# One mixer and expert block on Trainium2: the softplus tail on GpSimd, B and C copied by ScalarE, and a new written-out order

**Profiler page.** How to read it: one execution, slowest core, us unless ns; L and a number is a source line. 1 busy time by engine, 2 the same in 40 slices (tenths; PEclk the granted TensorE clock), 3 DMA queues, 4 the chain that set the end, 5 groups by cost and what they waited for, 6 DMA issues and landing times.

```text
span 179.3 us, 2932 instructions
## 1 busy us (share of the span) xinstructions
PE 152.0 (85%) x966; PEld 61.2 (34%) x966; DVE 121.2 (68%) x330; ACT 95.0 (53%) x182; POOL 64.5 (36%) x83
## 2 busy tenths in 40 slices
PE   6930499999899999798899997895889699999960
PEld 2410334445444545343343443232232222223210
DVE  1640087899779899769999988995446973353461
ACT  1600524591662678746857674673474655855430
POOL 7430012000060300146530260652655623588580
PEclk9995589999999999999999999999999999999997
DMA  4604200000000000891000199020693025950004
GB/s 107 165 15 96 83 4 0 0 2 0 4 2 0 4 0 7 212 225 37 0 0 0 35 238 207 5 60 7 175 216 79 0 62 139 218 119 0 4 0 117
DMA packets 8344, 11.84 MB, mean 66 GB/s; under 512 B 3842, under 2 KB 7306, under 8 KB 7306
## 3 DMA queue, kind: packets, MB, share of 16 engines
q1 hardware_dynamic: 7152, 11.05, 26.9%
q10 hardware_dynamic: 1178, 0.61, 1.3%
HBM read 10.48 MB, written 1.18 MB: 65 GB/s over the span
## 4 chain that ended last, share of the span: by engine, by line
PE 63%; DVE 15%; issue 8%; DMA 5%; POOL 3%; ACT 3%; SPq 0%; DVEq 0%; POOLq 0%; ACTq 0%
PE pm L1014 14%; PE pe L1137 7%; PE pe L1124 6%; PE pe L1014 5%; PE pm L1137 4%; PE pm L1124 4%; DMA gates<-cwd 4%; PE pr L1141 3%; DVE tmp L909 3%; PE pm L1024 2%; PE pr L1075 2%; POOL acc L419 1%; DVE lg L671 1%; PE pm L1032 1%; PE pm L991 1%
## 5 line engine op out<-in xcount | busy, mean ns | idle before, releaser
L419 POOL TENSOR_TENSOR acc<-acc,tmp 128x512 f32<-128x512 f32 x27 | 34.3, 1276 | 26.1 <-DVE tmp L909 25.6
L585 ACT ACTIVATE hid<-pe,b1T 128x512 f32<-128x512 f32 x48 | 30.2, 681 | 12.5 <-PE pe L1124 12.3
L1124 PE MATMUL pe<-fst,w 64*128 64x512 f32 x96 | 26.9, 635 | 2.3 <-ACT hid L585 2.3
L909 DVE SCALAR_TENSOR_TENSOR tmp<-pe,b2T,gates 128x512 f32<-128x512 f32 x24 | 17.9, 746 | 13.9 <-PE pe L1137 12.6
L1137 PE MATMUL pe<-hid,w 128*64 128x512 f32 x96 | 25.8, 613 | 1.5 <-DVE tmp L909 1.5
L1014 PE MATMUL pm<-pad,wT 64*128 64x512 f32 x108 | 25.1, 600 | 0.0
L384 POOL TENSOR_TENSOR r<-ve,halves 128x8 f32<-128x8 f32 x4 | 6.6, 1662 | 40.9 <-DVE dtp L624 21.1
L612 DVE SCALAR_TENSOR_TENSOR bcc<-bcp,cw_bc,bcc 128x256 f32<-128x256 f32 x32 | 15.4, 482 | 1.0
L585 ACT ACTIVATE hid<-pm,b1T 128x512 f32<-128x512 f32 x16 | 10.1, 686 | 6.8 <-PE pm L1124 5.3
L1014 PEld LDWEIGHTS pm<-pad,wT 64*128 64x128 f32 x108 | 9.9, 185 | 11.0 <-issue 11.0
L402 POOL TENSOR_TENSOR rg<-ge,halves 128x8 f32<-128x8 f32 x4 | 6.6, 1642 | 18.5 <-DVE ge L863 18.5
(11 more groups left out here) (221 smaller groups left out, 249.6 us busy)
## 6 DMA issues: line engine op xcount, KB each, us to landing
gates<-cwd SPq DMA_DIRECT2D x16, 512.0 KB, 7.3
xin<-in_x_dram SPq DMA_DIRECT2D x7, 128.0 KB, 2.9
out_dram<-acc SPq DMA_DIRECT2D x7, 128.0 KB, 2.8
w<-in_L_ffn_W_dram SPq DMA_DIRECT2D x2, 256.0 KB, 3.4
w<-in_L_ffn_W_dram ACTq DMA_DIRECT2D x1, 256.0 KB, 4.4
xin<-in_x_dram ACTq DMA_DIRECT2D x1, 128.0 KB, 2.7
cwd<-cwS SPq DMA_DIRECT2D x4, 32.0 KB
out_dram<-acc ACTq DMA_DIRECT2D x1, 128.0 KB, 2.5
```

Of the source, the lines that this page charges most:

```text
L419: pool.tensor_tensor(acc[p][:], (x2 if e == 0 else acc)[p][:], tmp[ln][e % 2][:], ALU.add).then_inc(summed[ln].sem, 1)
L585: act.activation(hid[ln][e % 2][:, q, :], expert_banks(g)[q][:], ACT.Gelu, bias=b1T[:, e:e + 1]).then_inc(hid_in[ln].sem, 1)
L909: dve.scalar_tensor_tensor(out=tmp[ln][e % 2][:], in0=expert_banks(g)[2][:], scalar=b2T[:, e:e + 1], in1=gates[p][:, e, :], op0=ALU.add, o ...
L1124: ins = pe.matmul(expert_banks(g)[q][:], w1[half, e, :], fst[p][half, :], start=True, stop=True)
```

**Old kernel.**

- median of 3 runs: 181.52 us (181.01 to 182.63)
- the profiled execution: 181.16 us
- its span, first to last instruction: 179.3 us
- TensorE busy: 152.0 us (85%), 966 matmuls
- VectorE busy: 121.2 us (68%)
- ScalarE busy: 95.0 us (53%), eleven table loads of 1.28 us among it
- GpSimd busy: 64.5 us (36%)
- granted TensorE clock, mean: 0.966

**Reference program.**

```python
zxbcdt = einsum('bhwc,oc->bhwo', ln(x), W_in)              # 64 -> 128 z, 128 x, 16 B, 16 C, 8 dt
dt  = softplus(zxbcdt[..., dt part] + dt_bias)             # 8 heads per pixel
xBC = silu(depthwise_conv3x3(x, B, C) + conv_b)
dA  = -(dt * -exp(A_log))
KV  = einsum('bln,blhd->bhnd', B, x * dA)
y   = einsum('bln,bhnd->blhd', C, KV) + x * D
out = layernorm(y * silu(z)) @ W_out.T
x   = x + out
t   = tokens(x); t = t + sum_e gate_e * (gelu(ln(t) @ W1_e + b1_e) @ W2_e + b2_e)
```

**Change tried.** Three things. From s = u/(u+2) on, the softplus runs on GpSimd, as step `sf1`, in twelve instructions with five coefficients in place of seven; VectorE keeps three instructions (`sf0`). The copy of B and C from their PSUM bank is ScalarE's instead of VectorE's. And the whole table `PLAN` is another one; two lines of its start stand in the diff.

```diff
 PLAN = """
-busy0 busy0 busy0 busy0 busy0 busy0 busy0 busy0 sq0 busy0 tb0 tw0 tap0 busy0 ta0 busy0 busy0 sm0 busy0 se0 busy0
-tr0 tT0 ve0 ini0 sq1 sq2 pw0 wa0 te0 tf0 busy0 dtv0 rx0 sm1 wae0 rb0 wb0 se1 xn0 ex0 sf00 tr1 wbe0 cv00 sq3 ea0
+busy0 busy0 busy0 busy0 busy0 busy0 busy0 busy0 sq0 busy0 tb0 busy0 tw0 tap0 busy0 ta0 busy0 busy0 sm0 busy0 se0
+busy0 tr0 tT0 ini0 ve0 sq1 pw0 wa0 te0 tf0 wb0 rx0 dtv0 rb0 ex0 wae0 sm1 xn0 busy0 se1 sf00 cv00 wbe0 ea0 nm0
...
-        dt_dve, dt_exp = count("dt_dve", 17), count("dt_exp")
+        dt_dve, dt_exp, dt_pool = count("dt_dve", 6), count("dt_exp"), count("dt_pool", 12)
...
+        ATANH = [2.0 * a for a in (1.0000000039388746, 0.33333157967539767, 0.20012426861771102, 0.1398070941680168,
+                                   0.1408732863454966)]
...
+                elif step == "sf1":
+
+                    c, q = dt_pool, dtq[p][:]
+                    pool.wait_ge(dt_dve.sem, dt_dve.at(g, 6))
+                    pool.tensor_tensor(q, dts[p][:], dts[p][:], ALU.mult).then_inc(c.sem, 1)
+                    pool.wait_ge(c.sem, c.at(g, 1))
+                    pool.tensor_tensor(dtq2[p][:], q, q, ALU.mult).then_inc(c.sem, 1)
+                    pool.tensor_scalar(dtp[p][:], q, ATANH[1], ATANH[0], ALU.mult, ALU.add).then_inc(c.sem, 1)
+                    pool.tensor_scalar(dto[p][:], q, ATANH[3], ATANH[2], ALU.mult, ALU.add).then_inc(c.sem, 1)
+                    pool.tensor_scalar(dtm[p][:], dtv[p][:], 0.0, None, ALU.max).then_inc(c.sem, 1)
+                    pool.wait_ge(c.sem, c.at(g, 2))
+                    pool.tensor_scalar(dte[p][:], dtq2[p][:], ATANH[4], None, ALU.mult).then_inc(c.sem, 1)
+                    pool.wait_ge(c.sem, c.at(g, 6))
+                    pool.tensor_tensor(dte[p][:], dte[p][:], dto[p][:], ALU.add).then_inc(c.sem, 1)
...
+                    pool.wait_ge(c.sem, c.at(g, 10))
+                    pool.tensor_tensor(dte[p][:], dte[p][:], dtm[p][:], ALU.add).then_inc(c.sem, 1)
+                    if g == 0:
+                        pool.wait_ge(i_act, ACT_EXPA)
+                    if g > 1:
+                        pool.wait_ge(v_in.sem, v_in.at(g - 2, 2))
+                    pool.wait_ge(c.sem, c.at(g, 11))
+                    pool.tensor_tensor(dA[p][:], dte[p][:], expA[:].unsqueeze(1).broadcast_to([P, NT, NH]),
+                                       ALU.mult).then_inc(c.sem, 1)
...
+                elif step == "bcp":
+                    if g < 2:
+                        act.wait_ge(i_pool, POOL_PAD[g])
+                    else:
+                        act.wait_ge(bc_conv.sem, bc_conv.at(g - 2, TAPS))
+                    act.wait_ge(bc_ps.sem, bc_ps.at(g, 1))
+                    act.activation(bcp[p][:, 1:1 + HH, 1:1 + WW], b2[:, 0:L].rearrange("p (h w) -> p h w", h=HH),
+                                   ACT.Copy).then_inc(bcp_in.sem, 1)
...
-                elif step == "bcp":
-                    if g > 1:
-                        dve.wait_ge(bc_conv.sem, bc_conv.at(g - 2, TAPS))
-                    dve.wait_ge(bc_ps.sem, bc_ps.at(g, 1))
-                    dve.tensor_copy(bcp[p][:, 1:1 + HH, 1:1 + WW],
-                                    b2[:, 0:L].rearrange("p (h w) -> p h w", h=HH)).then_inc(bcp_in.sem, 1)
...
-                    dve.wait_ge(dt_dve.sem, dt_dve.at(g, 17))
+                    dve.wait_ge(dt_pool.sem, dt_pool.at(g, 12))
```

More of the change, by code:

```diff
@@ L24 @@
[L24 to L33, removed]
@@ L163, in metaformer_block @@
         dtp = two("dtp", [P, NT, NH])
+        dtq2 = two("dtq2", [P, NT, NH])
+        dtm = two("dtm", [P, NT, NH])
+        dto = two("dto", [P, NT, NH])
+        dte = two("dte", [P, NT, NH])
         dA = two("dA", [P, NT, NH])
@@ L397, in steps @@
                         pool.memset(rank[:, e:e + 1], float(E - e)).then_inc(i_pool, 1)
+                elif step == "sf1":
[11 more added lines that the diff above has]
+                    pool.tensor_tensor(dte[p][:], dte[p][:], dto[p][:], ALU.add).then_inc(c.sem, 1)
+                    pool.wait_ge(c.sem, c.at(g, 7))
+                    pool.tensor_tensor(dte[p][:], dte[p][:], dtq2[p][:], ALU.mult).then_inc(c.sem, 1)
+                    pool.wait_ge(c.sem, c.at(g, 8))
+                    pool.tensor_tensor(dte[p][:], dte[p][:], dtp[p][:], ALU.add).then_inc(c.sem, 1)
+                    pool.wait_ge(c.sem, c.at(g, 9))
+                    pool.tensor_tensor(dte[p][:], dte[p][:], dts[p][:], ALU.mult).then_inc(c.sem, 1)
+                    pool.wait_ge(c.sem, c.at(g, 10))
[7 more added lines that the diff above has]
+                                       ALU.mult).then_inc(c.sem, 1)
                 elif step == "pwg":
@@ L806, in steps @@
                                              op1=ALU.max).then_inc(dt_dve.sem, 1)
-                elif step == "bcp":
-                    if g > 1:
-                        dve.wait_ge(bc_conv.sem, bc_conv.at(g - 2, TAPS))
-                    dve.wait_ge(bc_ps.sem, bc_ps.at(g, 1))
-                    dve.tensor_copy(bcp[p][:, 1:1 + HH, 1:1 + WW],
-                                    b2[:, 0:L].rearrange("p (h w) -> p h w", h=HH)).then_inc(bcp_in.sem, 1)
                 elif step in ("k0", "k1", "k2"):
                     convolve(int(step[-1]), g)
-                elif step in ("sf0", "sf1"):
-                    softplus(int(step[-1]), g)
+                elif step == "sf0":
+                    dve.wait_ge(dt_exp.sem, dt_exp.at(g, 1))
+                    dve.tensor_scalar(dtd[p][:], dtu[p][:], 2.0, None, ALU.add).then_inc(dt_dve.sem, 1)
+                    dve.wait_ge(dt_dve.sem, dt_dve.at(g, 4))
+                    dve.reciprocal(dtd[p][:], dtd[p][:]).then_inc(dt_dve.sem, 1)
+                    dve.wait_ge(dt_dve.sem, dt_dve.at(g, 5))
+                    dve.tensor_tensor(dts[p][:], dtu[p][:], dtd[p][:], ALU.mult).then_inc(dt_dve.sem, 1)
                 elif step in ("v0", "v1"):
```

26 lines of the change are left out of this document (18 added, 8 removed).

**Outcome.** The edit saved 6.7% of the run time.

| | before | after |
|---|---|---|
| median of 4 runs | 181.86 us (181.01 to 182.63) | 169.42 us (169.21 to 170.57) |
| ratio, 95% interval | 1 | 0.9333 (0.928 to 0.9386) |
| profiled execution, span | 181.16, 179.3 | 170.57, 168.8 |

The change made the kernel 6.7% faster. I had forecast 171.3 us and a range of 167 to 176. The profiled span came out at 168.8 us where the sum said 169.1. So the total stands, but we will see that one of its terms was wrong and was made good by others.

What follows compares the result with a forecast made beforehand. TensorE's order of work bounds the kernel, with one hole from a late image. Span 179.3 - 11.0 + 1.3 + 1.0 - 1.5 = 169.1, plus 1.86 outside the span and 0.3 to the median: 171.3 us, range 167 to 176.

Steps and rivals of the forecast that it cites:

- The hole: Start of kernel: ScalarE's square of group 2 waits 9.7 us for its image; moved, group 0's convolution starts 11.0 us earlier.
- the walk: Step-by-step estimate of the start: group 0's convolution at 13.3 us, group 1's at 28.7, with 9.7 us kept there.
- GpSimd's price: Softplus tail on GpSimd: 0.32 us an operation, 4.7 us a chain of twelve, against 2.8 on VectorE.
- Rival 3: Every small GpSimd operation has a high fixed price; from 0.74 us each the gain is gone, 193 us at 1.0; chance 0.04.
- The shared access: GpSimd's small operations and VectorE's taps hold each other up, so VectorE's saved 3.2 us a group is roughly given back.
- Rival 2: The shared access decides: GpSimd chains of 9.7 us come late by 9.4 instead of 1.0; 175 to 179 us; chance 0.17.
- rival 4: The wait is only renamed: another queue stops for a late transfer, the hole stays; 180 to 182 us; chance 0.04.
- rival 1: The order pays more: most of 6.5 us of gaps filled and VectorE freer, another -4; 167 us; chance 0.2.
- The rooms: Time from quotient to first need of GpSimd's chain: about 9, 7, 5.4 and 8 us for groups 0 to 3.
- +1.0: Lateness booked for group 2's GpSimd chain: 4.7 to 8 us against 5.4 of room, late by 0 to 2.6.
- The new order: Group 1's whole convolution now stands behind group 0's y; 1.3 us of the early gain is given back.
- -1.5: Behind 60 us: group 3's later y fills part of PE's gaps among group 1's experts; between -4 and +1.

Runs made afterwards that it cites:

- run 1: Kernel before with only the squares of groups 2 and 3 placed later in ScalarE's order: 170.80 us, ratio 0.9386.
- run 2: The changed kernel with group 2's square put back directly behind group 1's: 180.35 us, ratio 0.9915.
- run 10: Kernel before, order untouched, with group 2's image loads issued by SP right behind group 1's: 174.71 us, ratio 0.9536.
- run 9: The changed kernel with twelve more unused 128x64 products per group on GpSimd ahead of each chain: 177.55 us, ratio 0.9698.
- run 4: The old code (softplus and copy on VectorE) in the new order: 173.99 us, ratio 0.9554.
- run 7: The changed kernel with the copy of B and C back on VectorE: 169.18 us, ratio 0.9266.
- run 8: The changed kernel with the softplus tail back on VectorE, the copy still on ScalarE: 172.60 us, ratio 0.946.
- run 6: New code in the old order, both squares late, with the quotients and GpSimd chains of groups 2 and 3 earlier: 172.70 us, ratio 0.9449.
- run 11: The changed kernel with SP issuing the second half of a group's gates only after the first landed: 169.59 us, ratio 0.9268.
- run 3: The new code (softplus on GpSimd, copy on ScalarE) in the order of before: 186.94 us, ratio 1.0249.
- run 12: Kernel before with both squares late and only the copy of B and C moved to ScalarE: 172.06 us, ratio 0.9417.

**Why the prediction was right, and where it was not.**

**The hole: right, and shown.** The pow, spread, transposes and convolution came at 9.05, 10.74, 11.42 and 12.97; the walk had 9.53, 11.2, 11.9 and 13.3. The walk to group 1's convolution gave 28.7, the trace 29.06. The granted clock of the stretch is 1.00. Runs 1, 2 and 10 show the cause from three sides: the square moved alone, put back alone, and fed early.

**GpSimd's price: right.** Estimated 0.32 an operation and 4.7 us a chain; measured 0.24 to 0.38 for most (0.44 to 0.46 beside six taps in a row; L414, max against a constant, is dearer: 0.53 in the mean), and chains of 4.8, 4.9, 5.0 and 5.8 us. Rival 3, from 0.74 us an operation on, is out.

**The shared access: wrong.** The step "What VectorE saves, 3.2 a group, is then roughly given back ... I take nothing" rested on L671 beside an add of 1.28 us. That stall exists, but it did not carry over to short operations: no tap above 0.551 where I foretold 0.8, chains under 6 us where I foretold 6 to 9, and 0.8 us for 48 more operations in run 9. Where taps follow in a row the cost fell on GpSimd instead, about 0.12 us an operation (0.44 against 0.32) where I had allowed up to 0.485. VectorE kept 9.8 us of busy time. Of this 2 to 5 us reach the end in the new order (runs 4, 7 and 8), not nothing. Rival 2 is out as well, and rival 4 with the hole's going. Of rival 1 the half "VectorE freer in truth" came, of its filled gaps only the 0.8 us named below.

**The rooms: half wrong.** From the quotient's end to the first need of dA or of a pow behind it the trace gives 9.3, 13.7, 6.2 and 13.1 us; I had walked 9, 7, 5.4 and 8. For groups 1 and 3 the room is 1.6 to 2 times as long, but there the chain also starts 5 us late, since GpSimd is busy with pows and adds (37.25 in the timeline above), a queueing that I left out. Both errors cancel: no v waits for dA after the change, and group 2, for which I booked +1.0, had 1.1 us to spare. Doubling the chain (run 9) used that up.

**The new order: its small terms off, their sum near.** Gaps other than the hole went from 27.3 - 9.7 = 17.6 to 17.9 - 0.6 = 17.3 us, 0.3 less. Booked were gaps of 0.85 in the walk, +1.0 for group 2 and -1.5 behind 60 us, together +0.35. By parts: behind 60 us PE's gaps were 15.5 us and are 14.7, so half of the -1.5 came; ahead of 60 us, the hole left out, they were 2.1 and are 2.6, so 0.5 of the 0.85; and of the +1.0 nothing came, as no v waits for dA. These errors have opposite signs, and that part of the hit is luck; the 9.7 us of the hole are not. What I had not booked is that the order needs the moved softplus. Without it the new order costs 3.2 us against run 1 (run 4), of it 2.6 us in PE's gaps, and 2.3 of those lie ahead of 60 us, where VectorE is nearly full (18.19 of 20 us from 40 to 60).

**What the parts are worth.** The squares are worth 11.1 us (run 1) in the old code and order, and group 2's alone 10.9 in the new (run 2). The other changes together took 170.80 to 169.42, which the intervals do not tell apart. The copy on ScalarE, booked at nothing, is worth nothing that can be told here: 1.4 us where the softplus is on VectorE too (run 4 to run 8), again with intervals that overlap.

**The last 2 us.** I foretold 171.0 for the profiled execution, and it took 170.57. The median lies 1.15 below that execution, while before's lay 0.36 above its own and I had added 0.3. The distance of one execution from the median can't be read from a profile.

**Open.** What the new code costs the old order, since taking v's wait away (run 6) brought nothing that can be told; whether the copy costs anything in the old order; what sets the landing of the first gates, if not the second half (run 11). Runs 7 and 11 have the lowest ratios, but their intervals overlap that of the change, so I name no version as better.

**What to carry to other kernels.**

In a queue that runs in order, put every instruction that waits for a transfer behind all that doesn't need it, at the time when the transfer lands by the trace; an early place for it is no gift but a gate, and closing one gate may uncover the next (run 10). Moving a chain to an idle, slower engine paid in the order that left room for the longer way (2 to 5 us), and the same move cost about 2 us in the order that left none, so test code and order crosswise. Lateness beyond the room costs, as run 9 shows; that the missing room is the whole reason in the old order is not shown. A stall seen beside one long operation is no price for many short ones: double the suspected load and read the busy time of the engine that is said to suffer.

**What I had not expected of the hardware.**

A GpSimd chain of twelve dependent operations beside VectorE's taps costs VectorE next to nothing (median tap 0.485 before and after, maximum 0.486 before and 0.551 after). It costs GpSimd a little, 0.44 us an operation beside six taps in a row against 0.32 without taps. The router's product beside the long adds still takes up to 1.289 us.

The granted clock can fall again in mid-kernel. The clock rows of the profiled executions of runs 3 and 9, in this order (slices of 4.65 and 4.39 us):

```profile
PEclk9985569999999999999999996998799999999997
PEclk9999999999999996999999999699999999999998
```

Each dip behind the start comes at a stretch in which PE waited. In run 9 PE sat idle for 3.00 us until 65.13, for v, and the clock was 0.50, the 1.2 GHz level, from 66 to 68 us; it sat idle for 2.65 us until 109.60 and the clock was 0.50 from 110 to 111. In run 3 the idle times were 2.16 us until 110.92 and 1.48 until 128.14, in run 12 1.47 until 112.47. Over the wider windows, 105 to 145 us in run 3 and 60 to 80 in run 9, the clock was 0.91. The kernel before had the same wait as run 12, 1.47 us until 123.03 for the same tile `cw`, and 6.5 us of gaps from 105 to 145 us, and stayed at 1.00. So neither one gap's length nor a window's sum of gaps decides it here, and what does is open. What such a fall costs can be read from run 12's executions: 171.61 to 172.64 us with a lower mean clock against 170.85, some 1 to 2 us.
